# Where the softmax denominators' reciprocals and the normalisation stand in an attention pipeline

## The chip, the cores and the metric

One core of one Trainium2 chip runs the whole layer in one launch. The metric is the device time of an execution in microseconds (us). The kernel before takes 3074.24 us, the median of 3 runs (3073.7 to 3077.11).

## What is computed

A residual around a conditioned transformer layer on x of 2 x 2048 tokens with 512 features:

```python
def _attention(x, Wq, Wk, Wv, Wo):
    q = (x @ Wq.T).reshape(B, L, H, dh)      # H = 16, dh = 32
    ...
    attn = jnp.einsum('blhd,bmhd->bhlm', q, k) / scale
    p = jax.nn.softmax(attn, axis=-1)
    o = jnp.einsum('bhlm,bmhd->blhd', p, v).reshape(B, L, D)
    return o @ Wo.T
...
x = x + _attention(_tc_rmsnorm(x, t, g1w, g1b, b1w, b1b), Wq, Wk, Wv, Wo)
return x + _swiglu(_tc_rmsnorm(x, t, g2w, g2b, b2w, b2b), gate_w, hid_w, out_w)
```

The outer function adds x once more. Everything is 32-bit floating point; operands of the large products are split into a high and a low part, so that one product is three matmuls.

## The kernel before

It runs in three stages: the projections to q, k and v, the attention, and the output projection with the gated feed-forward. The change touches the attention alone.

**Chunks and periods.** The attention is cut into 32 chunks (`STAGES`), numbered 0 to 31 (`LAST`): one chunk is 512 queries of 4 heads against 2048 keys. A chunk has 8 periods (`PERIODS`), 0 to 7. In a full period TensorE (PE) issues 8 score matmuls for the row maxima of a later chunk (`p2a_smax`, line 1246), 8 transposed score matmuls for the exponentials of this chunk (`p2a_sT`, line 1235), in the fixed order of `ORDER`, and then 16 matmuls with the values (`p2a_o_ps`, line 1264), which belong to the exponentials of the period before. In period 3 (`DEN_PERIOD`) it also sums the denominators of the chunk before (line 1275). In period 7 it first transposes the finished maxima (line 1253).

**Who works beside PE.** VectorE (DVE) reduces each of the 8 maxima tiles of a period (line 958); `p2a_smax` has four slots, so PE's fifth tile waits for DVE's first reduction. In period 6 DVE finishes and negates the maxima (line 964), in period 7 it copies the transposed row (line 973). ScalarE (ACT) takes the 8 exponentials of a period (line 786); `p2a_sT` has three banks, and the last transposed score of a chunk takes bank 1 and not bank 0 (`s_bank`, `s_before`), so that it waits for the exponential two tiles back. GpSimd (POOL) adds the exponentials of a period in two halves (line 391), and issues accumulating transfers of 1 MB that add these pair sums into `p2a_total` (`move_sum`, line 400, six a chunk). An exponential of period p needs POOL's sums of period p - 2, because the probabilities have four tiles.

**The denominators.** PE's sums of line 1275 are copied by DVE to `den_sb` (`copy_den`, line 980, period 3), inverted in four pieces of 128 columns (`invert`, line 986), and POOL multiplies them into the output tile `o_sb` (`normalize`, line 407), which ACT had evacuated. SyncE (SP) stores the tile (`store_o`, line 565). `den_sb` is one tile, so `copy_den` of the next chunk waits for the normalisation of this one.

**The orders around the change**, all written out by hand. DVE's `chunk` inverts one piece at the end of each of the periods 4 to 7. POOL's `chunk` normalises behind its sums of period 7. SP's `chunk(c)` waits until the scores of chunk c - 1 are issued, starts seven loads of 256 KB (q, k and v for later chunks), sends the row of maxima (`send_rows`, line 558), which needs DVE's period 7, and then stores chunk c - 1, which needs POOL's normalisation. The last chunk has functions of its own (`attend_last` on PE, `last_chunk` on DVE): it holds no maxima, and DVE splits and adds the first output projection there (`split_o`, lines 991 and 993).

Of the kernel before, what the change touches and what calls it, by code (L numbers as in the profile page):

```python
# [46 lines left out]
def layer(nc, xT, cT, wT, modT, mod_bias, woT, w_blocks, ones_in, ident_in, qk_scr, v_scr, o_scr,  # L47
# [10 lines left out]
    QT = CH // P  # L58
# [6 lines left out]
    PERIODS = MT // 2  # L65
# [9 lines left out]
    DEN_PERIOD = 3  # L75
# [3 lines left out]
    LAST = STAGES - 1  # L79
# [14 lines left out]
    with ExitStack() as ctx:  # L94
# [209 lines left out]
        def left(c):  # L304
            return STAGES - 1 - c
# [13 lines left out]
        def den_item(c):  # L319

            return first_item(c) + ((DEN_PERIOD + 1) * PER if left(c) >= 1 else 2)
# [9 lines left out]
        with nc.Block() as block:  # L331

            @block.gpsimd
            def _(pool):
# [35 lines left out]
                def landed(c, j):  # L370

                    pool.wait_ge(total_in[j % 2], c * 48 + 16 * (j // 2))

                def add_half(c, j, half):
                    at = 2 * j % TILES
                    heads = slice(half * HG // 2, (half + 1) * HG // 2)
                    if half == 0:
                        pool.wait_ge(exp_done, c * EXPS + 2 * HG * (j + 1))
                    if j < 2:

                        if half == 0 and c > 1:
                            pool.wait_ge(smax_free, den_item(c - 1) + MSLOTS + 1)
                        out = total[:, c % 2, j, heads, :]
                    else:

                        if half == 0 and j >= 2 + SUMS:
                            landed(c, j - SUMS)
                        elif half == 0 and c > 0:
                            landed(c - 1, j - SUMS + MOVED)
                        out = pair_sum[:, (c * MOVED + j - 2) % SUMS, heads, :]  # L390
                    pool.tensor_tensor(out, prob[:, at, heads, :], prob[:, at + 1, heads, :], ALU.add  # L391
                                       ).then_inc(pair_added, 1)

                def move_sum(c, j):

                    pool.wait_ge(pair_added, 2 * (c * PERIODS + j + 1))
                    if j >= 4:
                        landed(c, j - 2)
                    pool.sem_inc(pair_settled, 1)
                    pool.dma_start(total[:, c % 2, j % 2, :, :],  # L400
                                   pair_sum[:, (c * MOVED + j - 2) % SUMS, :, :],
                                   accum_op=ALU.add).then_inc(total_in[j % 2], 16)

                def normalize(c):
                    pool.wait_ge(evacuated, c + 1)
                    pool.wait_ge(inverted, (c + 1) * QT)
                    pool.tensor_tensor(o_sb[:, c % 2, :], o_sb[:, c % 2, :], den_sb[:, :], ALU.mult
                                       ).then_inc(o_ready, 1)

                def chunk(c):  # L410
                    for j in range(PERIODS):
                        add_half(c, j, 0)
                        if j > 2:
                            move_sum(c, j - 1)
                        elif j == 0 and c > 0:
                            move_sum(c - 1, PERIODS - 1)
                        add_half(c, j, 1)
                        if j == PERIODS - 1 and c > 0:
                            normalize(c - 1)

                for c in range(STAGES):
                    chunk(c)
# [37 lines left out]
            def _(sp):  # L460
# [59 lines left out]
                def load_v(bg, quarter):  # L520
                    g, b, par = bg % GROUPS, bg // GROUPS, bg % 2
                    rows_of = slice(quarter * QUARTER, (quarter + 1) * QUARTER)
                    sp.dma_start(vbuf[par][:, rows_of, :],
                                 v_scr[b, rows_of, :, bass.ds(g * P, P)].rearrange("i p d -> p i d")
                                 ).then_inc(v_in[par][quarter], 16)
# [7 lines left out]
                def load_q(c):  # L533
                    for r in range(3):
                        load_q_part(c, r)
# [26 lines left out]
                def store_o(c):  # L562
                    sp.wait_ge(o_ready, c + 1)
                    bg = c // CPB
                    sp.dma_start(o_scr[bg % GROUPS, bg // GROUPS, c % CPB, :, :],
                                 o_sb[:, c % 2, :]).then_inc(o_stored[c % 2], 16)
# [44 lines left out]
                def chunk(c):  # L611
                    if c > 0:
                        sp.wait_ge(sT_ready, c * EXPS)
                    if left(c) >= 3:
                        load_q(c + 3)
                    if c // CPB + 1 < STAGES // CPB:
                        load_k(c // CPB + 1, c % CPB)
                        if c % CPB == 0 and c > 0:
                            sp.wait_ge(pv_done, c * MT)
                        load_v(c // CPB + 1, c % CPB)  # L620
                    if left(c) >= 1:
                        send_rows(c + 1, max_item(c))
                    if c == LAST - 2:
                        for part_n in range(2):
                            sp.dma_start(wo_part[:, part_n, :, :].bitcast(F32),
                                         wo_scr[part_n].rearrange("p (k n) -> p k n", k=KT)
                                         ).then_inc(wo_in, 16)
                        load_o(0)
                    if c == LAST - 1:
                        load_y(0, 0)  # L630
                    if c > 0 and c < LAST:
                        store_o(c - 1)

                for c in range(CPB):
                    project_chunk(c)
# [233 lines left out]
            def _(dve):  # L869
# [112 lines left out]
                def invert(piece, item):  # L982
                    if piece == 0:
                        dve.wait_ge(smax_free, item + MSLOTS + 1)
                    cols = slice(piece * P, (piece + 1) * P)
                    dve.reciprocal(den_sb[:, cols], den_sb[:, cols]).then_inc(inverted, 1)

                def split_o(o):

                    dve.wait_ge(o_in, o * 16 + 16)  # L990
                    dve.tensor_copy(hs[o][:, 0, :, :], o_raw[:, :, :]).then_inc(first_hi, 1)
                    dve.wait_ge(first_hi, o + 1)
                    dve.tensor_tensor(hs[o][:, 1, :, :], o_raw[:, :, :],
                                      hs[o][:, 0, :, :].bitcast(F32), ALU.subtract
                                      ).then_inc(o_split, 1)
# [32 lines left out]

                def last_chunk():

                    split_o(0)
                    dve.wait_ge(x_loaded[0], 16)
                    take_o(0, TAIL)
                    take_o(1, TAIL + 1)
                    copy_den(LAST - 1, TAIL + 2, (TAIL + 2) % MSLOTS)
                    for piece in range(QT):
                        invert(piece, TAIL + 2)
                    split_o(1)
                    take_o(2, TAIL + 3)
                    take_o(3, TAIL + 4)  # L1040
                    sum_squares(0)
                    invert_root(0)
                    scale_x1(0)

                def chunk(c):
                    item = first_item(c)
                    rest = left(c)
                    at = 0
                    for p in range(PERIODS):
                        if p == PERIODS - 1 and rest >= 1:  # L1050
                            copy_rows(c + 1, item + at, (item + at) % MSLOTS)
                            at += 1
                        for x in range(p * PER, (p + 1) * PER):
                            if x < REST and rest >= 1:
                                reduce(item + at, (item + at) % MSLOTS, EARLY + x)
                                at += 1
                                if x == REST - 1:
                                    negate(c + 1, item + at - 1)
                            elif x >= REST and rest >= 2:
                                reduce(item + at, (item + at) % MSLOTS, x - REST)  # L1060
                                at += 1
                        if p == DEN_PERIOD and c > 0:
                            copy_den(c - 1, item + at, (item + at) % MSLOTS)
                            den_at = item + at
                            at += 1
                        if p >= DEN_PERIOD + 1 and c > 0:
                            invert(p - DEN_PERIOD - 1, den_at)

                dve.sem_inc(smax_free, MSLOTS)
                for k in range(QKV):  # L1070
# [520 lines left out]
```

## Time and profile before

| What | Value |
|---|---|
| median of 3 runs | 3074.24 us |
| the profiled execution | 3065.7 us, its span 3063.9 us, clock 0.996 |
| PE busy | 3008.4 us (98%) |
| DVE busy | 2037.8 us (67%) |
| ACT busy | 1393.1 us (45%) |
| POOL busy | 1647.0 us (54%) |
| DVE reciprocals of line 986 | 128, 119.2 us |
| POOL normalisations of line 407 | 32, 49.6 us |

Busy time is the union of an engine's instructions. PE's share is high in every stage, yet its matmuls are pipelined and their ends modelled, so that short waits show as a longer distance between two groups of matmuls and not as idle time. The attention's periods are best read from the starts of the 16 value matmuls.

### The profile page before, as it was taken

To read this page: it belongs to the slowest core of one execution; us is meant where nothing else is said; L and a number is where in the kernel's file an instruction comes from. 1 tells how busy PE (TensorE), PEld (TensorE's weight loads), DVE (VectorE), ACT (ScalarE), POOL (GpSimd) and SP (SyncE) were. 2 spreads that over 40 slices of the span, in tenths; PEclk is the share of its full clock that TensorE was granted. 3 is DMA by queue.
4 is the path that set the end of the run, shared out by engine and by line. 5 is a ranking of instruction groups with operands and counts; after the bars stand their busy time and mean duration, and the time that the engine had idled before them with its cause. 6 is when DMAs were issued, how large, how long until landed. Compare 5 with 4: busy or idle time off the path is not lost.

```text
span 3063.9 us, 39260 instructions
## 1 busy us (share of the span) xinstructions
PE 3008.4 (98%) x14960; PEld 2027.3 (66%) x14960; DVE 2037.8 (67%) x2872; ACT 1393.1 (45%) x2504; POOL 1647.0 (54%) x840
## 2 busy tenths in 40 slices
PE   7999999999999999999999999999999999999999
PEld 5778655555555555555555554778888878888887
DVE  4557888888898888889898885743333376333233
ACT  3221567676666666667676665411111132111111
POOL 4300689898998989899898988111121010211110
PEclk9999999999999999999999999999999999999999
DMA  6874578887888888788888778300000231100001
GB/s 223 293 251 172 127 165 180 166 182 164 173 171 171 181 165 183 164 174 171 172 178 166 155 169 205 143 21 21 21 21 21 80 132 43 41 21 21 21 0 55
DMA packets 129282, 396.98 MB, mean 130 GB/s; under 512 B 12368, under 2 KB 29648, under 8 KB 100832
## 3 DMA queue, kind: packets, MB, share of 16 engines
q0 software_dynamic: 30336, 213.92, 33.7%
q1 hardware_dynamic: 98784, 180.91, 19.7%
q8 instruction: 100, 1.64, 0.2%
q14 instruction: 62, 0.51, 0.0%
HBM read 126.06 MB, written 67.11 MB: 63 GB/s over the span
## 4 chain that ended last, share of the span: by engine, by line
PE 90%; DVE 3%; ACT 2%; POOL 2%; issue 2%; DMA 1%; ACTq 0%; POOLq 0%; SPq 0%; DVEq 0%
PE p_bank L1433 22%; PE p2a_smax L1246 16%; PE p2a_sT L1235 15%; PE p2a_o_ps L1264 14%; PE p_bank L1451 11%; PE p_tile L1200 8%; PE p_bank L1396 2%; PE p2a_smax L1275 2%; ACT p2a_prob L786 1%; DMA p2a_total<-p2a_pair_sum 1%; POOL p2a_pair_sum L391 1%; POOL p2a_total L391 1%; DVE p_a L1109 0%; PE p2a_smax L1354 0%; PE p_ss L1187 0%
## 5 line engine op out<-in xcount | busy, mean ns | idle before, releaser
L958 DVE TENSOR_REDUCE p_part<-p2a_smax 128x1 f32<-128x512 f32 x2048 | 1247.6, 678 | 107.5 <-PE p2a_smax L1246 103.7
L786 ACT ACTIVATE p2a_prob<-p2a_sT 128x512 f32<-128x512 f32 x2048 | 1060.8, 602 | 477.2 <-PE p2a_sT L1235 452.7
L391 POOL TENSOR_TENSOR p2a_pair_sum<-p2a_prob 128x1024 f32<-128x1024 f32 x384 | 964.5, 2517 | 147.3 <-ACT p2a_prob L786 146.6
L1246 PE MATMUL p2a_smax<-p2a_kbuf,p2a_qbuf 96*128 96x512 f32 x2048 | 755.4, 411 | 1.9 <-DVE p_part L958 1.5
L1235 PE MATMUL p2a_sT<-p2a_qbuf,p2a_kbuf 97*128 97x512 f32 x2048 | 743.3, 404 | 11.1 <-ACT p2a_prob L786 11.0
L1246 PEld LDWEIGHTS p2a_smax<-p2a_kbuf,p2a_qbuf 96*128 96x128 f32 x2048 | 386.8, 189 | 272.3 <-DVE p_part L958 157.2
L1235 PEld LDWEIGHTS p2a_sT<-p2a_qbuf,p2a_kbuf 97*128 97x128 f32 x2048 | 387.2, 189 | 170.8 <-ACT p2a_prob L786 112.0
L1264 PE MATMUL p2a_o_ps<-p2a_prob,p2a_vbuf 128*32 128x512 f32 x4096 | 495.2, 601 | 0.0
L1106 DVE TENSOR_TENSOR p_act_sb<-p_bank,p_act_sb 128x512 f32<-128x512 f32 x128 | 88.4, 691 | 520.1 <-ACT p_act_sb L819 520.1
L391 POOL TENSOR_TENSOR p2a_total<-p2a_prob 128x1024 f32<-128x1024 f32 x128 | 330.4, 2823 | 173.2 <-ACT p2a_prob L786 173.1
L819 ACT ACTIVATE p_act_sb<-p_bank 128x512 f32<-128x512 f32 x128 | 76.5, 598 | 715.1 <-PE p_bank L1433 715.1
L1433 PE MATMUL p_bank<-p_h,p_hi_even 128*128 128x512 f32 x1024 | 319.6, 394 | 4.4 <-DVE p_h L1018 4.4
L1433 PE MATMUL p_bank<-p_h,p_hi_odd 128*128 128x512 f32 x1024 | 316.0, 390 | 0.0
L1264 PEld LDWEIGHTS p2a_o_ps<-p2a_prob,p2a_vbuf 128*32 128x32 f32 x4096 | 107.2, 109 | 218.0 <-issue 153.4
L1433 PEld LDWEIGHTS p_bank<-p_h,p_hi_even 128*128 128x128 f32 x1024 | 193.7, 189 | 47.4 <-issue 7.2
L1433 PEld LDWEIGHTS p_bank<-p_h,p_hi_odd 128*128 128x128 f32 x1024 | 192.2, 188 | 40.7 <-issue 1.0
L1433 PE MATMUL p_bank<-p_h,p_lo_even 128*128 128x512 f32 x512 | 200.2, 391 | 0.0
L1433 PE MATMUL p_bank<-p_h,p_lo_odd 128*128 128x512 f32 x512 | 199.2, 389 | 0.0
L1200 PE MATMUL p_tile<-p_h,p_w_part 128*128 128x512 f32 x768 | 186.6, 398 | 10.1 <-DVE p_h L911 10.1
L1109 DVE TENSOR_TENSOR p_a<-p_act_sb,p_a 128x512 fp32r<-128x512 f32 x128 | 129.0, 1008 | 92.9 <-ACT p_a L825 92.9
L438 POOL CAST p_hi_even<-p_gu_raw 128x2048 fp32r<-128x2048 f32 x6 | 11.4, 1898 | 324.9 <-PE p_bank L1451 324.9
L400 POOL DMA_DIRECT2D p2a_total<-p2a_pair_sum x192 | 177.7, 925 | 1.5 <-issue 1.5
(100 smaller groups left out, 2736.7 us busy)
## 6 DMA issues: line engine op xcount, KB each, us to landing
p2a_total<-p2a_pair_sum POOLq DMA_DIRECT2D x192, 1024.0 KB, 7.3
qk_scr<-p_out_qk SPq DMA_DIRECT2D x128, 256.0 KB, 3.1
p2a_kbuf<-qk_scr SPq DMA_DIRECT2D x96, 256.0 KB, 11.1
p2a_qbuf<-qk_scr SPq DMA_DIRECT2D x96, 256.0 KB, 5.1
p_gu_raw<-in_w_blocks SPq DMA_DIRECT2D x12, 1024.0 KB, 5.1
p_xc<-in_xT SPq DMA_DIRECT2D x8, 1024.0 KB, 8.3
v_scr<-p_out_v SPq DMA_DIRECT2D x32, 256.0 KB, 2.4
p2a_vbuf<-v_scr SPq DMA_DIRECT2D x32, 256.0 KB, 12.3
```

The costliest lines, as they stand in the source:

```text
L391: pool.tensor_tensor(out, prob[:, at, heads, :], prob[:, at + 1, heads, :], ALU.add).then_inc(pair_added, 1)
L400: pool.dma_start(total[:, c % 2, j % 2, :, :], pair_sum[:, (c * MOVED + j - 2) % SUMS, :, :], accum_op=ALU.add).then_inc(total_in[j % 2], 16)
L786: act.activation(prob[:, i % TILES, h, :], sT[:, s_bank(n), :], ACT.Exp, scale=SCALE).then_inc(exp_done, 1)
L958: dve.tensor_reduce(part[:, k // KC, k % KC:k % KC + 1], smax[:, slot, :], AX_X, ALU.max).then_inc(smax_free, 1)
L1106: dve.tensor_tensor(act_sb[:, pair, :], bank[:, 2 * pair + 1, :], act_sb[:, pair, :], ALU.mult).then_inc(gu_free, 1)
L1109: dve.tensor_tensor(a[:, pair, 1, :], act_sb[:, pair, :], a[:, pair, 0, :].bitcast(F32), ALU.subtract).then_inc(a_ready, 1)
L1200: mm = pe.matmul(tile[:, bank, :], lhs, rhs, start=(kt == 0 and n == 0), stop=(kt == KT - 1 and n == 2))
L1235: pe.matmul(sT[:, s_bank(n), :], kbuf[c // CPB % 2][:, h, i * P:(i + 1) * P], qbuf[c % 4][:, h, :], start=True, stop=True).then_inc(sT_rea ...
L1246: pe.matmul(smax[:, slot, :], qbuf[c % 4][0:ROWS, h, q * P:(q + 1) * P], kbuf[c // CPB % 2][0:ROWS, h, kc * CH:(kc + 1) * CH], start=True, ...
L1264: mm = pe.matmul(o_ps[cols, :], vbuf[c // CPB % 2][:, i, cols], prob[:, i % TILES, h, :], start=(i == 0), stop=(i == MT - 1))
L1433: mm = pe.matmul(bank[:, 2 * (t % 2) + which, :], wp[w][stat][:, gate_up(w, which, kt, ht)], hc[:, mov, kt, :], start=(n == 0), stop=(n == ...
L1451: mm = pe.matmul(bank[:, 4 + f, :], wp[w][stat][:, down(ht, f)], a[:, t % 2, mov, :], start=(ht == 0 and n == 0), stop=(ht == HT - 1 and n ...
```

## The change

In chunk c, from 1 to 30, DVE inverts the first piece of chunk c - 1's denominators at the end of period 5, and the other three at the ends of periods 0, 1 and 2 of chunk c + 1; the last chunk takes these three at its start. POOL normalises chunk c - 2 between its two sums of period 2. SP stores chunk c - 2 behind the seven loads and ahead of the row of maxima. Chunk 30's own reciprocals and normalisation, and chunk 31's, stay where they were.

```diff
                         elif j == 0 and c > 0:
                             move_sum(c - 1, PERIODS - 1)
+                        if j == DEN_PERIOD - 1 and c > 1:
+                            normalize(c - 2)
                         add_half(c, j, 1)
-                        if j == PERIODS - 1 and c > 0:
+                        if j == PERIODS - 1 and c == LAST:
                             normalize(c - 1)
...
                         load_v(c // CPB + 1, c % CPB)
+                    if c > 1:
+                        store_o(c - 2)
                     if left(c) >= 1:
                         send_rows(c + 1, max_item(c))
...
-                    if c > 0 and c < LAST:
-                        store_o(c - 1)
...
                 def last_chunk():
 
+                    for piece in range(1, QT):
+                        invert(piece, None)
                     split_o(0)
...
-                        if p >= DEN_PERIOD + 1 and c > 0:
-                            invert(p - DEN_PERIOD - 1, den_at)
+                        if p < DEN_PERIOD and c > 1:
+                            invert(p + 1, None)
+                        if p == DEN_PERIOD + 2 and c > 0:
+                            invert(0, den_at)
```

DVE in one chunk before, from the copy of the denominators in period 3 to the last piece in period 7 (a row x8 or x4 is a run of maxima reductions):

```order
L980 COPY p2a_den_sb<-p2a_smax 128x512
L958 TENSOR_REDUCE p_part<-p2a_smax 128x1 x8
L986 RECIPROCAL p2a_den_sb<-p2a_den_sb 128x128
L958 TENSOR_REDUCE p_part<-p2a_smax 128x1 x8
L986 RECIPROCAL p2a_den_sb<-p2a_den_sb 128x128
L958 TENSOR_REDUCE p_part<-p2a_smax 128x1 x4
L964 TENSOR_REDUCE p_negmax<-p_part 128x16
L958 TENSOR_REDUCE p_part<-p2a_smax 128x1 x4
L986 RECIPROCAL p2a_den_sb<-p2a_den_sb 128x128
L973 COPY p2a_rows<-p2a_smax 16x128
L958 TENSOR_REDUCE p_part<-p2a_smax 128x1 x8
L986 RECIPROCAL p2a_den_sb<-p2a_den_sb 128x128
```

DVE with the change, from period 4 of one chunk to period 2 of the next:

```order
L960 TENSOR_REDUCE p_part<-p2a_smax 128x1 x16
L988 RECIPROCAL p2a_den_sb<-p2a_den_sb 128x128
L960 TENSOR_REDUCE p_part<-p2a_smax 128x1 x4
L966 TENSOR_REDUCE p_negmax<-p_part 128x16
L960 TENSOR_REDUCE p_part<-p2a_smax 128x1 x4
L975 COPY p2a_rows<-p2a_smax 16x128
L960 TENSOR_REDUCE p_part<-p2a_smax 128x1 x16
L988 RECIPROCAL p2a_den_sb<-p2a_den_sb 128x128
L960 TENSOR_REDUCE p_part<-p2a_smax 128x1 x8
L988 RECIPROCAL p2a_den_sb<-p2a_den_sb 128x128
L960 TENSOR_REDUCE p_part<-p2a_smax 128x1 x8
L988 RECIPROCAL p2a_den_sb<-p2a_den_sb 128x128
```

Periods 4, 6 and 7 hold no reciprocal any more; periods 0, 1 and 2 have one each behind their 8 reductions.

SP in one chunk before, from one row of maxima to the next:

```order
L558 DMA p2a_qbuf<-p2a_rows 1x16x128
L565 DMA o_scr<-p2a_o_sb 128x512
L529 DMA p2a_qbuf<-qk_scr 32x4x512 x3
L510 DMA p2a_kbuf<-qk_scr 32x4x512 x3
L523 DMA p2a_vbuf<-v_scr 128x4x128
L558 DMA p2a_qbuf<-p2a_rows 1x16x128
```

The same stretch of SP with the change:

```order
L560 DMA p2a_qbuf<-p2a_rows 1x16x128
L531 DMA p2a_qbuf<-qk_scr 32x4x512 x3
L512 DMA p2a_kbuf<-qk_scr 32x4x512 x3
L525 DMA p2a_vbuf<-v_scr 128x4x128
L567 DMA o_scr<-p2a_o_sb 128x512
L560 DMA p2a_qbuf<-p2a_rows 1x16x128
```

The store, which waits for POOL, stood ahead of the seven loads and now stands behind them.

## Rows read from the trace of the kernel before

**Rows 1.** Page, chain that ended last: shares of the span by engine.
```profile
PE 90%; DVE 3%; ACT 2%; POOL 2%; issue 2%; DMA 1%; ACTq 0%; POOLq 0%; SPq 0%; DVEq 0%
```

**Rows 2.** Windows, chunk 16, period 5: length, then busy PE, PEld, DVE, ACT, POOL.
```profile
1236.56:1242.38 5.82, 5.82 (x34) 3.28 (x33) 5.82 (x10) 4.13 (x8) 5.62 (x4) 1.00 0.57 113
```

**Rows 3.** Timeline of DVE, chunk 16: start, length, line, [idle before].
```profile
1217.81 4.87 DVE L958 TENSOR_REDUCE p_part<-p2a_smax 128x1 f32<-128x512 f32 x8 [0.95 <-PE p2a_smax L1246]
...
1236.24 0.94 DVE L986 RECIPROCAL p2a_den_sb<-p2a_den_sb 128x128 f32<-128x128 f32 x1
1237.10 4.81 DVE L958 TENSOR_REDUCE p_part<-p2a_smax 128x1 f32<-128x512 f32 x8
...
1249.03 4.85 DVE L958 TENSOR_REDUCE p_part<-p2a_smax 128x1 f32<-128x512 f32 x8
```

**Rows 4.** Timeline of PE, chunk 16: value matmuls of periods 6 and 7.
```profile
1246.28 1.92 PE L1264 MATMUL p2a_o_ps<-p2a_prob,p2a_vbuf 128*32 128x512 f32 x16
...
1252.68 1.92 PE L1264 MATMUL p2a_o_ps<-p2a_prob,p2a_vbuf 128*32 128x512 f32 x16
```

**Rows 5.** Timeline of PE, chunk 0, the same place; this chunk has no reciprocals.
```profile
365.88 1.92 PE L1264 MATMUL p2a_o_ps<-p2a_prob,p2a_vbuf 128*32 128x512 f32 x16
...
371.77 0.49 PE L1235 MATMUL p2a_sT<-p2a_qbuf,p2a_kbuf 97*128 97x512 f32 x1 [0.24 <-ACT p2a_prob L786]
372.20 1.92 PE L1264 MATMUL p2a_o_ps<-p2a_prob,p2a_vbuf 128*32 128x512 f32 x16
```

**Rows 6.** Timeline of DVE, chunk 0: the reductions of period 7.
```profile
368.32 4.86 DVE L958 TENSOR_REDUCE p_part<-p2a_smax 128x1 f32<-128x512 f32 x8
```

**Rows 7.** Timeline of PE: value matmuls of period 0 in chunks 1 and 30.
```profile
378.03 1.92 PE L1264 MATMUL p2a_o_ps<-p2a_prob,p2a_vbuf 128*32 128x512 f32 x16
...
1796.64 1.92 PE L1264 MATMUL p2a_o_ps<-p2a_prob,p2a_vbuf 128*32 128x512 f32 x16
```

**Rows 8.** Timeline of POOL, chunk 16: sums of period 2, first of period 3.
```profile
1222.30 4.73 POOL L391 TENSOR_TENSOR p2a_pair_sum<-p2a_prob 128x1024 f32<-128x1024 f32 x2 [0.59 <-ACT p2a_prob L786]
1228.13 2.37 POOL L391 TENSOR_TENSOR p2a_pair_sum<-p2a_prob 128x1024 f32<-128x1024 f32 x1 [1.09 <-ACT p2a_prob L786]
```

**Rows 9.** Timeline of SP: loads of q in chunk 1 and in chunk 16.
```profile
372.30 2.86 SPq L529 DMA_DIRECT2D p2a_qbuf<-qk_scr  x3
...
1211.80 2.22 SPq L529 DMA_DIRECT2D p2a_qbuf<-qk_scr  x3
```

**Rows 10.** Timeline of POOL: issue of the last accumulation, chunk 0's, chunk 15's.
```profile
381.41 0.86 POOL L400 DMA_DIRECT2D p2a_total<-p2a_pair_sum  x1
...
1213.40 1.20 POOL L400 DMA_DIRECT2D p2a_total<-p2a_pair_sum  x1
```

**Rows 11.** DMA issues: these two accumulations, in the same order; last, us to landing.
```profile
p2a_total<-p2a_pair_sum POOLq DMA_DIRECT2D x1, 1024.0 KB, 12.7
...
p2a_total<-p2a_pair_sum POOLq DMA_DIRECT2D x1, 1024.0 KB, 14.1
```

**Rows 12.** Chain in order of time: the denominators' matmuls in chunks 1 and 16.
```profile
397.41 1.72 PE p2a_smax L1275 x16
...
1228.99 1.72 PE p2a_smax L1275 x16
```

**Rows 13.** Timeline of DVE, start of the last chunk: the split of the attention's output.
```profile
1837.11 1.37 DVE L991 CAST p_h<-p_o_raw 128x2048 fp32r<-128x2048 f32 x1
1838.52 11.42 DVE L993 TENSOR_TENSOR p_h<-p_o_raw,p_h 128x2048 fp32r<-128x2048 f32 x1
```

**Rows 14.** Timeline of POOL, the same stretch: normalisation, first sum of chunk 31.
```profile
1846.18 1.59 POOL L407 TENSOR_TENSOR p2a_o_sb<-p2a_o_sb,p2a_den_sb 128x512 f32<-128x512 f32 x1
1847.88 4.29 POOL L391 TENSOR_TENSOR p2a_total<-p2a_prob 128x1024 f32<-128x1024 f32 x1
```

**Rows 15.** Timeline of ACT, chunk 31: exponentials of period 0, first of period 2.
```profile
1843.78 4.03 ACT L786 ACTIVATE p2a_prob<-p2a_sT 128x512 f32<-128x512 f32 x8 [3.34 <-PE p2a_sT L1235]
...
1855.52 2.07 ACT L786 ACTIVATE p2a_prob<-p2a_sT 128x512 f32<-128x512 f32 x4 [2.19 <-POOL p2a_total L391]
```

## The prediction

> **What bounds the kernel now.** I read the chain that ended last first: 90% of the span is PE [rows 1]. So the question is where PE's groups of matmuls stand further apart than their own work, and whether a DVE reciprocal is the reason. Next I read the windows of one chunk. Period 5 lasts 5.82 us, and DVE is busy for all of it [rows 2]: 8 reductions and a reciprocal just fill a period. DVE's timeline shows the same in detail. In period 2, which has no reciprocal, the 8 reductions take 4.87 us and DVE idles 0.95 us [rows 3]. A reciprocal occupies 0.86 us, from its start at 1236.24 to the next reduction at 1237.10 [rows 3]. So a reciprocal fits into a period, with some 0.09 us to spare. Period 6 has the negation as well and period 7 the copied row, and there DVE does come late.
>
> How late, and what that costs, is read by setting period 7 of chunk 16 beside period 7 of chunk 0, which has no reciprocals. In chunk 0 the reductions of period 7 begin 368.32 - 365.88 = 2.44 us behind the start of period 6's value matmuls [rows 5, 6]; in chunk 16 it is 1249.03 - 1246.28 = 2.75 us [rows 3, 4]. DVE is 0.31 us late. From there to the value matmuls of period 7 PE takes 372.20 - 365.88 = 6.32 us in chunk 0 [rows 5] and 1252.68 - 1246.28 = 6.40 us in chunk 16 [rows 4]. A plain period is 5.82 us [rows 2]. So period 7 is 0.58 us too long, but 0.50 us of that stands in a chunk without any reciprocal. There PE's last transposed score waits for ACT [rows 5]: it takes the bank of the exponential two tiles back. Four slots of maxima swallow most of DVE's lateness. **The reciprocals cost PE 0.08 us a chunk.**
>
> That holds for the whole run of chunks: from period 0 of chunk 1 to period 0 of chunk 30 are 1796.64 - 378.03 = 1418.61 us, 48.92 us for each of 29 chunks [rows 7], and no chunk among them stands out.
>
> **The change, part by part.**
>
> *Reciprocals, chunks 1 to 29.* None is removed, all 128 stay. Periods 4, 6 and 7 lose theirs, so period 7 starts without lateness and should look like chunk 0's: 29 x 0.08 = 2.3 us less. Periods 0, 1 and 2 receive one each. What hides it is the 0.95 us of idle time behind the reductions [rows 3]. If that cover were 0.1 us short, the lateness would grow to 0.3 us by period 3, which is what chunk 16 carries into period 7 today for 0.08 us; period 3's denominators, which give DVE no reductions for 1.72 us [rows 12], would clear it. The ends are therefore 0 and 0.08 us a chunk, and I take 0. Period 5 keeps the reciprocal that it has.
>
> *Normalisation on POOL.* The multiplication takes at most 1.59 us [rows 14]. It now stands between the two sums of period 2. These run from 1222.30 to 1227.03, after which POOL idles 1.09 us before the first sum of period 3 [rows 8]. The rest, at most 0.5 us, delays sums that are needed two periods later, so it costs nothing. If POOL had to wait for the third reciprocal, that cover would shrink; but DVE's reductions of period 2 end at 1217.81 + 4.87 = 1222.68 [rows 3], the reciprocal 0.94 us later, 1223.6, and the first sum of period 2 ends about half-way through its pair, at 1224.7 [rows 8]. The copy of the next denominators waits for the normalisation, but it cannot start before the matmuls that begin at 1228.99 have ended [rows 12].
>
> *The store and the seven loads on SP.* The store used to hold the loads back until POOL had normalised, 1211.80 for chunk 16 [rows 9]. Now they start when the scores of the chunk before are issued. In chunk 16 that is just before the value matmuls of period 7, which by the chunk's length stand at 1252.68 - 48.92 = 1203.8 [rows 4, 7]: the loads come 8 us earlier. They meet other accumulations: the last one of chunk 15 is issued at 1213.40, takes 14.1 us and lands at 1227.5 [rows 10, 11], 1.5 us before the denominators need it at 1228.99 [rows 12]. This margin could become a stall. But chunk 1 already runs with early loads, since no store stands ahead of them: they go out at 372.30 [rows 9], 9.1 us before the last accumulation at 381.41, and that lands 12.7 us later, at 394.1 [rows 10, 11], 3.3 us before the denominators at 397.41 [rows 12]. The new order is chunk 1's, so I take no cost. The store now waits only for a normalisation in period 2, and ACT needs its tile again in the next chunk.
>
> *The start of the last chunk.* Here POOL bounds. Its first sum of chunk 31 starts at 1847.88 and takes 4.29 us instead of the 2.37 us of such a sum [rows 8, 14], because DVE's split holds it up: DVE's subtraction, issued at 1838.52, lasts 11.42 us [rows 13], ends at 1849.94, and plainly got going only when POOL paused behind its normalisation. ACT then waits 2.19 us for POOL in period 2 [rows 15]. Without that normalisation POOL pauses from 1846.18 until the exponentials of period 0 end at 1843.78 + 4.03 = 1847.81 [rows 14, 15]. The best end: nothing is in the way, and the sum ends at 1847.81 + 2.37 = 1850.2 instead of 1852.17, 2.0 us earlier. The worst: three reciprocals now precede the split where one did, 2 x 0.86 = 1.7 us later [rows 3], all of it on the path. POOL's pause is what the split waits for in any case, and the extra reciprocals end long before it, so I am nearer to the good end: 1.0 us less.
>
> The Trainium skill, page "SBUF — State Buffer", section "Who interferes with whom", says that a VectorE instruction with two SBUF inputs and a GpSimd instruction that reads SBUF exclude each other, and that the one issued first has the pair for its whole length. The row agrees with the exclusion and not with the order: 11.42 us passed before an instruction was through that had been issued ahead of POOL's next sums. By the page's order the split would be through well before chunk 31, POOL's first sum would not be held up, and this term would be the 2.0 us of the best end, the sum 4.3 instead of 3.3 us.
>
> **Sum:** 2.3 + 1.0 = 3.3 us less. The profiled execution, 3065.7 us with a span of 3063.9 us, would come to 3062.4 us; it lies 8.5 us below the median of the runs, 3074.24 us, to which the same 3.3 us apply: **3070.9 us**. No term scales with the difference between the two.
>
> **The rivals.**
>
> *A. The forecast,* 3070.9 us. About 0.2%, 6.1 us, is what a measurement of this kernel can tell from no change.
>
> *B. DVE is behind all of period 7's excess.* Then 29 x 0.58 = 16.8 us go, with the 1.0 us at the end 3056.4 us. For it: DVE is full in these periods [rows 2], and its lateness would stop the transposed scores that ACT needs. Against it: chunk 0, where 0.50 of the 0.58 us stand without a reciprocal [rows 5].
>
> *C. The early loads make the denominators late.* Place: the last accumulation of each of chunks 1 to 27, and PE's sums in period 3 of the next chunk, 27 of them with loads. It decides when the accumulation lands over 1.5 us later than today [rows 11, 12]; every further microsecond costs 27 us. At 2.0 us later, 0.5 x 27 = 13.5 us are lost, 3070.9 + 13.5 = 3084.4 us. For it: a transfer that meets the loads takes 14.1 us already, and now two would. Against it: chunk 1, with the same order and a margin of 3.3 us.
>
> *D. The split comes late in the last chunk,* 2.3 us gained and 1.7 us lost: 3074.24 - 0.6 = 3073.6 us.
>
> That the reciprocals don't move is excluded by the order; that they leave DVE's work as it is, 128 of them, is part of A.
>
> **The numbers.** A has 78%, B 9%, C 6%, D 7%. Within A the size of the last term and the scatter of the runs (3.4 us between their ends) leave 4% beyond 6.1 us of gain and 2% beyond 6.1 us of loss; of D 1% is as slow. Faster by over 0.2%: 9 + 4 = 13%. Slower: 6 + 2 + 1 = 9%. Within: 78%. The range takes in A and D with both ends of the unknown terms, from 3074.24 - 2.3 - 2.0 = 3069.9 to 3073.6 us, and the scatter on both sides, most of 3.4 us below and 2.4 us above: 3066.5 to 3076.0 us. B and C lie outside.
>
> **What would show it.** Right: period 7 of chunks 1 to 29 measures 6.32 us between value matmuls, periods 0 to 2 still 5.82 us; DVE's idle time in periods 0 to 2 nearly gone, and back in 4 and 7; the loads 8 us earlier, with the last accumulation landing before the denominators start; no wait of POOL for a reciprocal; ACT's wait in period 2 of chunk 31 shorter by about 1 us. Wrong: a period 7 near 5.82 us (B), a gap of PE ahead of the denominators in chunks 2 to 28 (C), periods 0 to 2 above 5.82 us (the cover of 0.09 us gone), or a later start of chunk 31's output projection (D).

## The result, and the profile after

The changed kernel takes 3065.6 us (median of 13 runs, 3062.55 to 3067.61). The kernel before, run again beside it, takes 3074.24 us (13 runs, 3066.17 to 3077.11). The ratio is 0.9978, 95% interval 0.9970 to 0.9987: 0.22% faster, some 6.8 us (4.0 to 9.2 us); the two medians lie 8.6 us apart. The forecast was 3.3 us less, 3070.9 us, with a range from 3066.5 to 3076.0 us. By the ratio the change takes 3067.5 us, inside that range; its median lies 0.9 us below the lower end.

The times of the kernel before are the first surprise, and the result can't be read without them. They fall in two groups with nothing in between: 3 of 13 runs at 3066.2 to 3068.6 us, 10 at 3073.6 to 3077.1 us. The changed kernel has one group. The execution behind [rows 1 to 15] took 3065.7 us; it belongs to the lower group, and the median to the upper.

**The run of chunks** went as forecast. PE's timeline of the changed kernel: the value matmuls of period 0 of chunks 1 and 30, those of periods 6 and 7 of chunk 16, and that chunk's denominators (line numbers have moved by up to 6):

```profile
379.37 1.92 PE L1270 MATMUL p2a_o_ps<-p2a_prob,p2a_vbuf 128*32 128x512 f32 x16
...
1228.98 1.90 PE L1281 MATMUL p2a_smax<-p2a_total,p_ones 128*32 128x512 f32 x16
...
1246.46 1.92 PE L1270 MATMUL p2a_o_ps<-p2a_prob,p2a_vbuf 128*32 128x512 f32 x16
...
1252.79 1.92 PE L1270 MATMUL p2a_o_ps<-p2a_prob,p2a_vbuf 128*32 128x512 f32 x16
...
1795.88 1.92 PE L1270 MATMUL p2a_o_ps<-p2a_prob,p2a_vbuf 128*32 128x512 f32 x16
```

Period 7 takes 1252.79 - 1246.46 = 6.33 us, against 6.40 us [rows 4] and chunk 0's 6.32 us [rows 5]. From chunk 1 to chunk 30 it is 1795.88 - 379.37 = 1416.51 us, 48.85 a chunk instead of 48.92 [rows 7]: 2.1 us less.

DVE's timeline of the changed kernel in periods 1 to 3 and 7 of chunk 16, in answer to [rows 3]:

```profile
1212.17 4.88 DVE L960 TENSOR_REDUCE p_part<-p2a_smax 128x1 f32<-128x512 f32 x8
1216.96 0.94 DVE L988 RECIPROCAL p2a_den_sb<-p2a_den_sb 128x128 f32<-128x128 f32 x1
1217.99 4.88 DVE L960 TENSOR_REDUCE p_part<-p2a_smax 128x1 f32<-128x512 f32 x8
1222.78 0.94 DVE L988 RECIPROCAL p2a_den_sb<-p2a_den_sb 128x128 f32<-128x128 f32 x1
1223.81 4.88 DVE L960 TENSOR_REDUCE p_part<-p2a_smax 128x1 f32<-128x512 f32 x8
...
1248.70 0.28 DVE L975 COPY p2a_rows<-p2a_smax 16x128 f32<-16x128 f32 x1 [0.41 <-PE p2a_smax L1259]
1248.91 4.85 DVE L960 TENSOR_REDUCE p_part<-p2a_smax 128x1 f32<-128x512 f32 x8
```

The idle time behind the reductions is gone, and the reductions still start every 5.82 us (1212.17, 1217.99, 1223.81). In period 7 they begin 1248.91 - 1246.46 = 2.45 us behind the value matmuls of period 6; it was 2.75 us.

POOL's timeline, and SP's queue, in the same chunk of the changed kernel, in answer to [rows 8 to 10]:

```profile
1213.16 0.90 POOL L400 DMA_DIRECT2D p2a_total<-p2a_pair_sum  x1
...
1222.48 2.38 POOL L391 TENSOR_TENSOR p2a_pair_sum<-p2a_prob 128x1024 f32<-128x1024 f32 x1 [1.07 <-ACT p2a_prob L788]
1224.82 1.30 POOL L407 TENSOR_TENSOR p2a_o_sb<-p2a_o_sb,p2a_den_sb 128x512 f32<-128x512 f32 x1
```

```profile
1204.06 2.85 SPq L531 DMA_DIRECT2D p2a_qbuf<-qk_scr  x3
...
1226.14 0.34 SPq L567 DMA_DIRECT2D o_scr<-p2a_o_sb  x1
```

The normalisation starts where the sum ends, with no wait for a reciprocal. The loads leave at 1204.06, 7.7 us earlier than in [rows 9], and the denominators' matmuls start at 1228.98. The timeline of before has them at 1228.81, and the whole chunk lies 0.18 us later now (1246.46 against 1246.28), so nothing is lost there.

**The start of the last chunk** is where the kernel before has its two groups. DVE, POOL and ACT of the changed kernel there, in this order, in answer to [rows 13 to 15]:

```profile
1835.81 2.58 DVE L988 RECIPROCAL p2a_den_sb<-p2a_den_sb 128x128 f32<-128x128 f32 x3
1838.31 5.12 DVE L993 CAST p_h<-p_o_raw 128x2048 fp32r<-128x2048 f32 x1
1843.46 6.99 DVE L995 TENSOR_TENSOR p_h<-p_o_raw,p_h 128x2048 fp32r<-128x2048 f32 x1
```

```profile
1845.91 2.38 POOL L391 TENSOR_TENSOR p2a_total<-p2a_prob 128x1024 f32<-128x1024 f32 x1
...
1849.40 7.94 POOL L391 TENSOR_TENSOR p2a_total<-p2a_prob 128x1024 f32<-128x1024 f32 x3
```

```profile
1854.35 2.29 ACT L788 ACTIVATE p2a_prob<-p2a_sT 128x512 f32<-128x512 f32 x4 [3.34 <-PE p2a_sT L1241]
```

The split is through at 1843.46 + 6.99 = 1850.45, and ACT waits for PE now, no more for POOL. In these two profiles that buys next to nothing: by PE's timeline chunk 31's eight distances between groups of value matmuls sum to 57.28 us before and 57.23 us after. In both, one group of value matmuls ran at a lower granted clock and took longer than the usual 1.92 us: 3.50 us from 1839.73 before (0.58 from 1840 to 1844), 3.61 us from 1850.03 after (0.76 from 1848 to 1852). The profiled execution of the change took 3065.47 us (span 3063.6 us), 0.2 us less than that of before, and not 3062.4 us. From the first to the last value matmuls it is 1.9 us shorter (1563.08 against 1565.02 us), but attention starts 1.3 us later (338.08 against 336.78), ahead of anything that the change touches, and 0.3 us are lost behind it. Where 6.8 us come from is thus not to be seen in this pair of profiles, and other executions of before are needed.

### The profile page after: what moved, and what is told of

It is laid out like the page before. It is cut to its first block, busy times and chain, and to the rows that moved or that the text cites. A ratio compares the mean times of both kernels' runs of the same rounds, so it can differ in the third digit from the quotient of the medians.

```text
span 3063.6 us, 39260 instructions
## 1 busy us (share of the span) xinstructions
PE 3007.1 (98%) x14960; PEld 2031.0 (66%) x14960; DVE 2047.9 (67%) x2872; ACT 1393.5 (45%) x2504; POOL 1647.4 (54%) x840
## 4 chain that ended last, share of the span: by engine, by line
PE 92%; DVE 3%; ACT 2%; issue 1%; POOL 1%; DMA 1%; ACTq 0%; POOLq 0%; SPq 0%; DVEq 0%
PE p_bank L1439 22%; PE p2a_smax L1252 16%; PE p2a_sT L1241 15%; PE p2a_o_ps L1270 15%; PE p_bank L1457 11%; PE p_tile L1206 8%; PE p_bank L1402 2%; PE p2a_smax L1281 2%; ACT p2a_prob L788 1%; POOL p2a_pair_sum L391 1%; DVE p_a L1115 0%; DMA p2a_total<-p2a_pair_sum 0%; PE p2a_smax L1360 0%; PE p_ss L1193 0%; DVE p_x_rms L1006 0%
## 5 line engine op out<-in xcount | busy, mean ns | idle before, releaser
L391 POOL TENSOR_TENSOR p2a_total<-p2a_prob 128x1024 f32<-128x1024 f32 x128 | 314.5, 2474 | 193.7 <-ACT p2a_prob L788 193.7
L1206 PEld LDWEIGHTS p_tile<-p_h,p_w_part 128*128 128x128 f32 x768 | 145.9, 190 | 44.3 <-issue 13.6
```

The costliest lines, as they stand in the source:

```text
L1206: mm = pe.matmul(tile[:, bank, :], lhs, rhs, start=(kt == 0 and n == 0), stop=(kt == KT - 1 and n == 2))
```

## The experiments

Two theories. *Seam:* the upper group comes from the start of the last chunk, where DVE's split of the first output tile (a subtraction with two SBUF inputs) gets no turn while POOL has instructions to run, and moving the normalisation of chunk 29 away from there removes it. *Rival:* the gain comes from the chunks in the middle, reciprocals or store and loads.

**1. The kernel before, unchanged.**

> The kernel before once more, nothing changed. Its 13 runs fall into two groups, 3 at 3066 to 3069 us and 10 at 3073 to 3077 us, and the profiled one is of the lower group. Seam theory (the 8 us between the groups lie where chunk 30 meets chunk 31: VectorE's split of the attention's output waits for a pause of GpSimd, and in the slower executions it misses the pause behind the normalisation): two groups again, ratio 1.000; if this profile is of the upper group, the split's subtraction lasts some 18 us instead of 11.4 and the last chunk's first periods are 6 to 8 us longer, all else alike. Rival (the granted clock: more stretches at half the clock): the extra time stands in half-clock stretches instead, and no single instruction is longer.

3068.24 us (12 runs: 9 at 3065.4 to 3069.4, 3 at 3072.9 to 3074.7), beside 3073.27 us for 35 more runs of it (17 in the lower group, 18 in the upper); ratio 0.9993 (0.9983 to 1.0003). So the median of one and the same kernel moves by 5 us with the number of runs that fall in either group. Its profiled execution fell in the upper group: 3072.86 us. DVE, POOL, PE and ACT of that execution at the start of the last chunk:

```profile
1836.16 1.37 DVE L991 CAST p_h<-p_o_raw 128x2048 fp32r<-128x2048 f32 x1
1837.56 21.60 DVE L993 TENSOR_TENSOR p_h<-p_o_raw,p_h 128x2048 fp32r<-128x2048 f32 x1
```

```profile
1837.67 4.70 POOL L391 TENSOR_TENSOR p2a_pair_sum<-p2a_prob 128x1024 f32<-128x1024 f32 x2
...
1842.91 2.71 POOL L391 TENSOR_TENSOR p2a_pair_sum<-p2a_prob 128x1024 f32<-128x1024 f32 x1
1845.24 1.62 POOL L407 TENSOR_TENSOR p2a_o_sb<-p2a_o_sb,p2a_den_sb 128x512 f32<-128x512 f32 x1
1846.48 2.71 POOL L391 TENSOR_TENSOR p2a_total<-p2a_prob 128x1024 f32<-128x1024 f32 x1
1848.79 1.24 POOL L400 DMA_DIRECT2D p2a_total<-p2a_pair_sum  x1
1849.39 7.61 POOL L391 TENSOR_TENSOR p2a_total<-p2a_prob 128x1024 f32<-128x1024 f32 x3
1867.20 4.74 POOL L391 TENSOR_TENSOR p2a_pair_sum<-p2a_prob 128x1024 f32<-128x1024 f32 x2 [10.19 <-ACT p2a_prob L786]
```

```profile
1859.27 0.77 PE L1354 MATMUL p2a_smax<-p_h,p_wo_part 128*128 128x512 f32 x1 [7.61 <-issue]
```

```profile
1860.49 0.60 ACT L786 ACTIVATE p2a_prob<-p2a_sT 128x512 f32<-128x512 f32 x1 [9.78 <-PE p2a_sT L1235]
```

The subtraction ends at 1859.16, 2.16 us after POOL's last sum (1857.00); eight POOL instructions that compute passed it. The output projection, which needs it, starts at once (1859.27), behind 7.61 us of idle PE. Chunk 31's eight distances sum to 65.31 us instead of 57.28. That is the upper group: 8.0 us more.

The lower group's subtraction [rows 13] ended at 1849.94, and 2.17 us before that, at 1847.77, POOL's normalisation ended [rows 14]. There the next sum had no exponentials yet, as they ended only at 1847.81 [rows 15], and POOL paused. Here they ended at 1845.20, 1.66 us before the normalisation (1846.86), and POOL goes on without a pause.

**2 to 4. One part of the change at a time.** The normalisation and store of chunk 29 alone moved into the last chunk:

```
+                        if j == DEN_PERIOD - 1 and c == LAST:
+                            normalize(c - 2)
                         add_half(c, j, 1)
-                        if j == PERIODS - 1 and c > 0:
+                        if j == PERIODS - 1 and c > 0 and c != LAST - 1:
                             normalize(c - 1)
...
-                    if c > 0 and c < LAST:
+                    if c > 0 and c < LAST - 1:
                         store_o(c - 1)
+                    if c == LAST:
+                        store_o(c - 2)
```

> The kernel before with one thing of the change: the normalisation and the store of chunk 29 move to the last chunk; every other reciprocal, normalisation and store stays where it was. Seam theory: the upper group of runs disappears, ratio about 0.998 (6 us less), period 7 of the chunks still 6.40 us. Rival (steady state: all the gain is the 0.08 us of each chunk): ratio 1.000.

3067.26 us (12 runs, 3064.19 to 3068.82, none in the upper group); ratio 0.9988 (0.9979 to 0.9997). Period 7 of the middle chunks stays at 6.40 us. DVE's subtraction, POOL's second pair and PE's value matmuls ahead of the pair's exponentials in its profile:

```profile
1838.58 15.77 DVE L997 TENSOR_TENSOR p_h<-p_o_raw,p_h 128x2048 fp32r<-128x2048 f32 x1
```

```profile
1849.21 2.98 POOL L391 TENSOR_TENSOR p2a_total<-p2a_prob 128x1024 f32<-128x1024 f32 x1
1853.45 5.52 POOL L391 TENSOR_TENSOR p2a_total<-p2a_prob 128x1024 f32<-128x1024 f32 x2 [1.25 <-ACT p2a_prob L790]
```

```profile
1845.34 3.44 PE L1268 MATMUL p2a_o_ps<-p2a_prob,p2a_vbuf 128*32 128x512 f32 x16
```

POOL runs out of exponentials at 1852.19; the subtraction ends 2.16 us later. This profile does not show that the missing instruction alone made the pause. PE ran these value matmuls at half clock (3.44 us instead of 1.92), which brought the exponentials late, as in [rows 13 to 15]. What the missing instruction does is to cut POOL's lag: the exponentials of chunk 31's period 0 end 0.42 us before POOL is free for them (1846.22 and 1846.64), where it was 1.66 us in experiment 1, so that a smaller delay of PE makes POOL pause.

The whole change but for chunk 29's part (its store and its reciprocals in chunk 30 go back as well, left out below):

```
-                        if j == DEN_PERIOD - 1 and c > 1:
+                        if j == DEN_PERIOD - 1 and 1 < c < LAST:
                             normalize(c - 2)
                         add_half(c, j, 1)
-                        if j == PERIODS - 1 and c == LAST:
+                        if j == PERIODS - 1 and c >= LAST - 1:
                             normalize(c - 1)
...
-                    for piece in range(1, QT):
-                        invert(piece, None)
...
```

> The whole change except at chunk 29, whose reciprocals, normalisation and store stay in chunk 30 as before. Seam theory: two groups of runs remain, both some 2 us lower than before's, ratio 0.9993; period 7 is 6.33 us. Rival (steady state, or the early loads): ratio 0.998, as with the whole change.

3071.65 us (12 runs: 3 at 3062.9 to 3065.9, 9 at 3071.2 to 3073.4); ratio 0.9993 (0.9982 to 1.0004). Period 7 has its 6.30 to 6.33 us, the two groups are back, with middles of 3063.1 and 3071.8 us, each about 4 us below that group of before in the same set (3067.6 and 3075.7 us). That is more than period 7's 2.1 us; the rest is not explained, and the lower group has only 3 runs here. Its profiled execution, 3072.26 us, has a subtraction of 21.60 us.

The change with its reciprocals back in periods 4 to 7:

```
-                    for piece in range(1, QT):
-                        invert(piece, None)
...
-                        if p < DEN_PERIOD and c > 1:
-                            invert(p + 1, None)
-                        if p == DEN_PERIOD + 2 and c > 0:
-                            invert(0, den_at)
+                        if p >= DEN_PERIOD + 1 and c > 0:
+                            invert(p - DEN_PERIOD - 1, den_at)
```

> The change without its VectorE part: normalisations and stores one chunk later, the reciprocals in periods 4 to 7 as before. Seam theory: nearly all the median's gain stays, ratio 0.9985 to 0.998, with period 7 back at 6.40 us (2 us more than the change). Rival (the reciprocals are what gains): ratio 1.000.

3068.26 us (12 runs: 10 at 3064.9 to 3069.0, 2 at 3072.4 and 3073.8); ratio 0.9991 (0.9980 to 1.0002). Period 7 is 6.40 us again: the reciprocals alone make the 0.07 us a chunk, the store and the loads nothing. That the upper group did not vanish is a miss. The subtraction takes 15.76 us, as in experiment 2 and again behind value matmuls at half clock (3.53 us), where the changed kernel needs 4.35 to 6.99 us. So the three reciprocals that stand ahead of the split in the change help as well: with them it comes later and is let in sooner.

The ratios of these three runs can't be told from the 0.9993 that experiment 1 gave for the same kernel, as the intervals overlap. What tells them apart is the share in the upper group: 21 of 47 runs of before in this set, 0, 9 and 2 of 12 in experiments 2, 3 and 4.

**5. The kernel before with a wait more.** If POOL's want of a pause is the cause, a pause made on purpose must cure it:

```
+                    if c == LAST:
+                        pool.wait_ge(o_split, 1)
```

ahead of chunk 31's first sum.

> The kernel before with nothing but one more wait: GpSimd waits for VectorE's split of the first output chunk before its first sum of chunk 31, a pause of up to 2.3 us. Seam theory (VectorE's subtraction cannot start while GpSimd runs one instruction on another): the subtraction ends right behind GpSimd's normalisation in every execution, some 11 us after its issue and never 21, the upper group of runs is gone, median 3064 to 3069 us against two groups of the kernel before; an added wait makes the kernel faster. Rival (the split is slow for another reason, such as its data or the transfers): two groups remain, or the time grows by the 2 us of the pause.

3066.18 us (11 runs, 3064.64 to 3069.88), beside 3074.02 us of before (28 runs, 9 in the lower group and 19 in the upper); ratio 0.9981 (0.9972 to 0.9990). A wait added to POOL makes the kernel 0.19% faster, without any other part of the change. DVE's subtraction and POOL at that place:

```profile
1841.50 11.48 DVE L995 TENSOR_TENSOR p_h<-p_o_raw,p_h 128x2048 fp32r<-128x2048 f32 x1
```

```profile
1849.20 1.63 POOL L407 TENSOR_TENSOR p2a_o_sb<-p2a_o_sb,p2a_den_sb 128x512 f32<-128x512 f32 x1
1853.06 2.36 POOL L391 TENSOR_TENSOR p2a_total<-p2a_prob 128x1024 f32<-128x1024 f32 x1 [2.24 <-DVE p_h L995]
```

The subtraction ends at 1852.98, 2.15 us behind the normalisation; POOL stands still for 2.24 us, none of the 11 runs is in the upper group, and the median falls by 7.8 us.

**6 to 8. The change again, and the same remedy elsewhere.** Behind attention DVE's four scalings wait in the same way, beside POOL's last normalisation of chunk 30 and its addition for the next stage. The change unchanged (6), the change with that addition waiting for the scalings (8), and with chunk 30's normalisation one period earlier too (7):

```
-                        if j == PERIODS - 1 and c == LAST:
+                        if j == PERIODS - 2 and c == LAST:
                             normalize(c - 1)
...
                 def start_y(o):
...
+                pool.wait_ge(xs_ready, KT)
                 start_y(0)
```

> The change itself, run again on the chip of this set, to compare the next two with. Seam theory: one group of runs near 3062 to 3068 us, none at 3072 us or above, subtraction 7 to 16 us long. Rival (the absence of the upper group in 13 runs was luck): some runs at 3071 us or above.

> The change, and the same lesson applied at the end of the attention: chunk 30's normalisation moves from period 7 to period 6 of the last chunk, and GpSimd's first addition to the residual waits until VectorE has scaled the first output chunk, whose four instructions take 9.6 us today and stand on the chain that ended last. Theory: they take 2.7 us, 6 to 7 us less than the change, about 3058 to 3059 us. Rival (something else ends last there): no difference from the change.

> The change, with GpSimd's first addition waiting for VectorE's scaling as in the run before, but chunk 30's normalisation left in period 7. Theory: the four instructions still wait for that normalisation, 1.2 us, and then run: 5 to 6 us less than the change, about 3060 us. Rival as before: no difference.

The change again: 3065.63 us (11 runs, none in the upper group), ratio 0.9982 (0.9973 to 0.9991). The wait alone: 3063.85 us, 0.9972 (0.9963 to 0.9981). Both: **3061.04 us** (6 runs, 3060.60 to 3061.34), 0.9967 (0.9955 to 0.9979), better than either kernel. Both edits fall short of what was expected: 1.8 and 4.6 us below the change. DVE behind attention in the change, then with the wait alone, then with both:

```profile
1902.36 9.61 DVE L1012 SCALAR_TENSOR_TENSOR p3s_xs<-p_x,mod,p_x_rms 128x512 f32<-128x512 f32 x4
...
1913.02 2.73 DVE L1020 SCALAR_TENSOR_TENSOR p_h<-p3s_xs,mod,p_h 128x512 fp32r<-128x512 f32 x4
```

```profile
1904.57 4.12 DVE L1013 SCALAR_TENSOR_TENSOR p3s_xs<-p_x,mod,p_x_rms 128x512 f32<-128x512 f32 x4
...
1909.75 6.18 DVE L1021 SCALAR_TENSOR_TENSOR p_h<-p3s_xs,mod,p_h 128x512 fp32r<-128x512 f32 x4
```

```profile
1901.92 2.92 DVE L1013 SCALAR_TENSOR_TENSOR p3s_xs<-p_x,mod,p_x_rms 128x512 f32<-128x512 f32 x4
...
1906.77 5.30 DVE L1021 SCALAR_TENSOR_TENSOR p_h<-p3s_xs,mod,p_h 128x512 fp32r<-128x512 f32 x4
```

The scalings shrink by 5.5 and 6.7 us, as meant. But the addition that waited for them now runs beside DVE's next four instructions, which grow by 3.5 and 2.6 us: about half of the gain is handed on. What is left shows from the last value matmuls to the end of the span: 3063.6 - 1901.16 = 1162.4 us in the change, 3062.5 - 1903.33 = 1159.2 us with the wait alone, 3059.5 - 1900.68 = 1158.8 us with both, so 3.3 and 3.6 us less. The execution with the wait alone gives 3.1 us of it back in a longer last chunk (60.37 against 57.23 us).

**9 to 11. Why two groups?** Three more profiles of the kernel before.

> The kernel before, unchanged, for one more profile. Theory (which of the two groups an execution falls in is decided by whether a half-clock stretch of PE slows chunk 31's period 0): if the granted clock is 1.00 from chunk 31's first scores to the end of POOL's normalisation of chunk 29, the split subtraction lasts some 21.6 us, PE's period 2 of chunk 31 about 16.6 us, and the execution is above 3072 us; if a half-clock stretch lies there, the subtraction is 16 us or shorter and the execution below 3070 us. Rival (the two groups come from elsewhere, and the length of the subtraction follows something else): the pairing of clock, subtraction and time breaks in at least one of these looks.

> As for the first look: a half-clock stretch in chunk 31's period 0 goes with a subtraction of 16 us or shorter and a time below 3070 us; none there goes with 21.6 us and a time above 3072 us. The rival expects the pairing to break.

> As for the first look: a half-clock stretch in chunk 31's period 0 goes with a subtraction of 16 us or shorter and a time below 3070 us; none there goes with 21.6 us and a time above 3072 us. The rival expects the pairing to break.

They took 3080.1, 3068.95 and 3074.91 us, with subtractions of 21.62, 17.02 and 21.61 us. (The 3080.1 us hold 2.3 us more than the 3074.91 us ahead of attention and 2.2 us more in chunk 31; why is not known.) The clock is in the windows (after the core's five engines comes PEclk, the granted clock). First the lower execution of [rows 13], then experiment 10, then experiment 11:

```profile
1840.00:1844.00 4.00, 4.00 (x19) 1.00 (x11) 4.00 (x1) 0.66 (x2) 4.00 (x4) 0.58 1.01 256
1844.00:1848.00 4.00, 3.78 (x18) 1.35 (x21) 4.00 (x1) 3.80 (x8) 3.90 (x4) 1.00 1.02 213
```

```profile
1844.00:1848.00 4.00, 3.77 (x14) 1.30 (x17) 4.00 (x1) 3.63 (x8) 4.00 (x4) 0.84 1.05 221
1848.00:1852.00 4.00, 3.71 (x17) 0.97 (x9) 4.00 (x1) 1.71 (x4) 4.00 (x5) 0.73 1.02 211
```

```profile
1844.00:1848.00 4.00, 4.00 (x22) 1.35 (x22) 4.00 (x1) 3.00 (x8) 4.00 (x4) 1.00 1.03 215
1848.00:1852.00 4.00, 3.69 (x16) 1.45 (x20) 4.00 (x1) 4.00 (x9) 4.00 (x4) 1.00 1.02 211
```

In the lower execution of [rows 13] PE ran at the lower of its two levels, 1.2 GHz instead of 2.4, for (1 - 0.58) x 4 / 0.5 = 3.4 us, in the value matmuls ahead of chunk 31's period 0. The exponentials came late, POOL paused, the subtraction got in. In experiment 10 the stretch lies one period later, at 1847 to 1850, and the subtraction gets in during the three sums that follow. That is a miss of the expected place and of the expected 16 us. In experiments 9 and 11, as in experiment 1, the granted clock is 1.00 from 1840 to 1852, POOL does not pause, and the execution is in the upper group. So of five profiles of before the two with a half-clock stretch there are in the lower group, and the three without one in the upper. The two go together; no run moved the stretch by itself, and what puts it there stays open.

The changed kernel is in the lower group without such a stretch ahead of the subtraction. Its granted clock in the profile of the change, then in experiment 6:

```profile
1844.00:1848.00 4.00, 3.69 (x22) 1.28 (x21) 4.00 (x1) 3.00 (x8) 4.00 (x2) 1.00 1.04 217
```

```profile
1840.00:1844.00 4.00, 3.77 (x16) 1.42 (x8) 3.97 (x2) 2.79 (x6) 4.00 (x3) 1.00 1.03 257
```

The subtraction got its turn behind the POOL sums that ended at 1848.29 and 1843.04. In experiment 5 the clock is 1.00 from 1840 to 1852, and the added wait lets it in. So a late PE is one way to a pause of POOL; the change and the wait do without it.

## Why the prediction came out as it did

*Reciprocals in chunks 1 to 29: right.* 2.3 us forecast, 2.1 us measured between chunks 1 and 30; the cover in periods 0 to 2 held at 5.82 us, and period 7 came down to chunk 0's. Runs with and without the moved reciprocals (6.30 to 6.33 against 6.40 us) show that they are the cause. The timelines show this term, and the medians can't: the change run again, 3065.63 us, lies 2.1 us under the middle of the lower group of before in its set, 3067.78 us, but experiment 5, which moves no reciprocal, lies 1.6 us under it too.

*Normalisation, store and loads in the middle: right, no cost.* The last accumulation of chunk 15 is issued at 1213.16, takes 12.4 us and lands at 1225.6, where it had landed at 1227.5. Rival C, that early loads would delay it, is refuted. So is rival B: a period 7 without lateness is 6.33 us and not 5.82. Rival D did not occur either: the output projection did not start later.

*The start of the last chunk: the step that failed.* "POOL's pause is what the split waits for in any case" took the pause of one execution for a property of the kernel. That pause had come from exponentials that a slower PE brought late; with the normalisation gone and the exponentials on time, POOL did not pause there at all (experiment 2). The term was 1.0 us, between 2.0 us less and 1.7 us more. Against the profiled execution it was worth 0.05 us, as ACT's wait for POOL was replaced by one for PE, slowed there in turn. Against the other executions it was worth 8.0 us, since without the pause the subtraction takes 21.60 us instead of 11.42 and PE stands still. "No term scales with the difference between the two" was the same mistake: the 8.5 us by which the median lay over the profiled execution were nearly all this stall, 8.0 us in experiment 1's chunk 31. With 10 of 13 runs in the upper group, whose middle lies 7.6 us above the lower one's, removing it is worth, by an estimate from these counts, 10/13 x 7.6 = 5.8 us on average; with 2.1 us that makes 7.9 us, where the ratio gives 6.8 us and its interval reaches from 4.0 to 9.2 us. That the time by the ratio still lies inside the stated range is luck: the range had room for the scatter of the runs, not for a stall that goes.

The bad end of this term was wrong as well. Three reciprocals ahead of the split were put down as a possible loss of 1.7 us. In four profiles with them ahead of it (the change twice, and experiments 7 and 8) the subtraction takes 6.99, 4.35, 4.35 and 4.33 us, in two without them and with the normalisation moved 15.77 and 15.76 us. There it ended 2.14 to 2.16 us behind the POOL sum that stands ahead of the issue of an accumulation. Why it is let in beside such an issue, and not before the change, is not settled.

The Trainium skill, page "SBUF — State Buffer", section "Who interferes with whom", says that a VectorE instruction with two SBUF inputs contends with a GpSimd instruction that reads SBUF, and that the one that issues first has the shared ports for its whole length. The exclusion is what all these rows show. The order is not, where POOL runs without a gap: in experiment 1 the subtraction is issued at 1837.56, 0.11 us before POOL's next sums, and runs after eight POOL instructions. Where POOL pauses, the trace agrees with the order: the second split's subtraction, issued at 1874.16 in the changed kernel, takes 2.29 us, and POOL's sum, issued 0.27 us behind it, takes 4.29 us instead of 2.38. The prediction weighed the disagreement at 11.42 us and did not ask what happens if POOL never pauses.

## What to carry to other kernels

When a profile lies 8 us from the median of its runs, find out what the two executions do differently before pricing a change near it. An instruction whose length depends on another engine's pause has no fixed price: look for what makes the pause. An engine that keeps others out by running without a gap may be worth a wait of its own at the right place, and the next instruction that the delayed work then meets has to be priced as well.

## What the runs showed of the hardware

A DVE subtraction with two SBUF inputs took 21.60 us where eight POOL instructions ran in a row, and 2.29 us where POOL had nothing to run. In twelve of its thirteen profiles it ended 2.14 to 2.17 us after the end of a POOL instruction: in eight POOL then waited, in the four with three reciprocals ahead POOL then issued an accumulation. (In the thirteenth, experiment 10, the row of POOL's sums does not show where it got in.) And in two executions a stretch of 3.4 us or so at half PE clock went with times that were some 7 us shorter: as far as the profiles tell, PE's delay there brought POOL's pause, and the pause let the subtraction in.
